# Attention rounds that norm and project the next chunk at once, with a reordered preparation, two sort keys, a shifted load and half stores

### Which function is being tuned?

```python
x = x + 0.5 * ffn(layernorm(x))       # first pass
x = x + attention(layernorm(x))
x = x + 0.5 * ffn(layernorm(x))       # second pass

def attention(x):                     # linear attention, 16 heads of 16
    q = k = elu(heads(x @ Wqk + bqk));  v = heads(silu(x @ Wv + bv));  u = silu(x @ Wu + bu)
    out = q @ (k.T @ v)               # per sequence and head
    return (u * layernorm(out, ln_g, ln_b)) @ Wo + bo

def ffn(h):
    shared = sigmoid(h @ sgw.T) * ((silu(h @ sg.T) * (h @ su.T)) @ sd.T)
    w = normalised top-8 of softmax(h @ router_w.T)
    return shared + sum over the 8 experts e of  w_e * ((silu(g_e) * u_e) @ down_e.T)
```

### What was edited?

- In `prepare`, the next chunk is transposed and routed ahead of the ranking and shared expert of the current one, and the statistics run two chunks ahead.
- The router sorts two keys rather than three per token, and the weights are normalised after sorting; the shared expert's gate is applied when its product is added.
- An attention round norms and projects chunk b+1 in the same round in which its products are added; the chain of small operations for the norms of chunk b's output and chunk b+1 runs without added rows between its steps, and the second pass's norms have a chain of their own. Adding products runs at most one and a half chunks ahead of the round, and no longer two and a half. The adding of the shared product and the sorting move by one round.
- The odd halves of `down` are loaded with one shifted DMA of nearly all of `down`, issued after the last normed chunk and the combination weights were stored, where four strided DMAs stood ahead of those stores.
- A block's product is stored in two halves, each when its own copy out of PSUM is done.

The core of the diff:

```diff
             def store(f, q, par):
                 b = 2 * q + par
                 n = f * NB + b
-                sp.wait_ge(ysa_ready, n + 1)
-                sp.wait_ge(ysb_ready, n + 1)
-                sp.dma_start(y_dram[bass.ds(b * BLK * P, BLK * P), :].rearrange("(t p) h -> p t h", p=P),
-                             ys[par].rearrange("p (t h) -> p t h", t=BLK)).then_inc(y_stored[par], 16)
+                for h, ready in enumerate((ysa_ready, ysb_ready)):
+                    sp.wait_ge(ready, n + 1)
+                    sp.dma_start(y_dram[bass.ds(b * BLK * P + h * 2 * P, 2 * P), :]
+                                 .rearrange("(t p) h -> p t h", p=P),
+                                 ys[par][:, h * 2 * H:(h + 1) * 2 * H].rearrange("p (t h) -> p t h", t=2)
+                                 ).then_inc(y_half_stored[2 * par + h], 16)
...
-            at_even = wd[I:P, :].rearrange("p (k u h two c) -> p k u h two c", k=KH, h=2, two=2, c=I)
-            odd = down[:, :].rearrange("p (k u h two c) -> p k u h two c", k=KH, h=2, two=2, c=I)
-            for k in range(KH):
-                for h in range(2):
-                    sp.dma_start(at_even[:, k, :, h, 0, :], odd[:, k, :, h, 1, :]).then_inc(odd_loaded, 16)
             store_xn(2 * NCH - 1)
             sp.wait_ge(comb_ready, 1)
             sp.dma_start(comb_dram, expo.rearrange("p j n -> p (j n)")).then_inc(comb_stored, 16)
+
+            sp.dma_start(wd[I:P, 0:E * H - I], down[:, I:E * H]).then_inc(odd_loaded, 16)
...
             def prepare():
                 apply_first(0)
                 xT_out(0)
+                apply_first(1)
                 for n in range(NCH):
                     logits_out(n)
+                    if n + 1 < NCH:
+                        xT_out(n + 1)
                     exp(n)
-                    if n + 1 < NCH:
-                        apply_first(n + 1)
-                        xT_out(n + 1)
+                    if n + 2 < NCH:
+                        apply_first(n + 2)
                     sT_out(n)
...
                 for b in range(NCH + 3):
+                    second = NCH + b - 2
+                    routes = 0 <= b - 2 < NCH
                     if b < NCH:
                         exp_tanh(b, TT - 1)
-                    if 0 <= b - 2 < NCH:
-                        xT_out(NCH + b - 2)
-                    if b + 1 < NCH:
-                        xaT_copy(b + 1)
+                    if routes:
+                        xT_out(second)
+                    if b < NCH:
+                        copy_out(kT_in_psum, b, mid_ps, lambda k: qT[:, k, :], qT_ready)
                     if 0 <= b - 1 < NCH:
                         oT_scaled(b - 1)
-                    if 0 <= b - 2 < NCH:
-                        logits_out(NCH + b - 2)
-                    if b < NCH:
-                        copy_out(kT_in_psum, b, mid_ps, lambda k: qT[:, k, :], qT_ready)
-                    if 0 <= b - 3:
-                        sT_out(NCH + b - 3)
-                    if 0 <= b - 2 < NCH:
-                        exp(NCH + b - 2)
+                    if routes:
+                        logits_out(second)
                     if b < NCH:
                         normed(b)
-                    if b + 2 < NCH:
-                        apply_a(b + 2)
+                    if b + 1 < NCH:
+                        apply_a(b + 1)
+                        xaT_copy(b + 1)
+                    if routes:
+                        exp(second)
+                    if b + 1 < NCH:
+                        exp_tanh(b + 1, 0)
+                        exp_tanh(b + 1, 1)
+                        u_tanh(b + 1, 0)
+                    if 0 <= b - 3:
+                        sT_out(second - 1)
                     if 0 <= b - 1 < NCH:
                         apply_second(b - 1)
                     if b + 1 < NCH:
-                        project_out(b + 1)
+                        exp_tanh(b + 1, 2)
+                        u_tanh(b + 1, 1)
...
             def slot_weights(n, c):
-                s0 = 15 * n
-                dve.wait_ge(weight_step, STEPS * n + 9)
-                for r, src in enumerate((e17, repl, key_lo)):
+                s0 = SORTS * n
+                dve.wait_ge(weight_step, STEPS * n + 8)
+                for r, src in enumerate((key_hi, key_lo)):
                     for j in range(TT):
...
+                dve.wait_ge(shared_step, 2 * n + 2)
                 nc.vector.tensor_tensor(act_s, act_s, lgs[:, :, E + 1 + I:RS], ALU.mult
-                                        ).then_inc(shared_step, 1)
-                dve.wait_ge(shared_step, 3 * n + 3)
-                nc.vector.tensor_tensor(act_s, act_s, sgate[:, 1, :, None].broadcast_to([P, TT, I]), ALU.mult
                                         ).then_inc(shared_gated, 1)
 
             def add_shared(n, c):
                 dve.wait_ge(s_down, n + 1)
-                for h in range(2):
-                    nc.vector.tensor_tensor(flat(c, h), flat(c, h), sy_ps[h][:, :], ALU.add
-                                            ).then_inc(x_shared, 1)
+                dve.wait_ge(shared_step, 2 * n + 2)
+                for j in range(TT):
+                    xc = x[:, c * TT + j, :]
+                    nc.vector.scalar_tensor_tensor(out=xc, in0=sy_ps[j // 2][:, j % 2 * H:(j % 2 + 1) * H],
+                                                   scalar=sgate[:, 1, j:j + 1], in1=xc, op0=ALU.mult, op1=ALU.add
+                                                   ).then_inc(x_shared, 1)
...
                 ln_stats(0, 0)
+                ln_stats(1, 1)
                 for n in range(NCH):
-                    if n + 1 < NCH:
-                        if n == 1:
-                            dve.wait_ge(x_rest_loaded, 16)
-                        ln_stats(n + 1, n + 1)
                     router_top(n)
                     if n:
                         add_shared(n - 1, n - 1)
+                    if n + 2 < NCH:
+                        if n == 0:
+                            dve.wait_ge(x_rest_loaded, 16)
+                        ln_stats(n + 2, n + 2)
                     router_weights(n, n)
                     shared_gate(n)
                     ranks(n, n)
...
-                    cols = []
-                    if 0 <= s - 2 < NCH:
-                        cols += range(0, TT)
-                    if s < NCH:
-                        in_stats(s)
-                        cols += range(TT, 2 * TT)
-                    if 0 <= s - 3:
-                        second_stats(s - 3)
-                        cols += range(2 * TT, 3 * TT)
+                def deviations(chain, cols):
+
                     dve.wait_ge(a_bn, stats_of[0])
-                    dve.wait_ge(newton, NEWTON * s)
+                    dve.wait_ge(newton, NEWTON * (chain - 1))
...
+                def norms(c):
+
+                    first, last = 0 if c else TT, 2 * TT if c < NCH else TT
+                    if c:
+                        dve.wait_ge(xa_ready, c)
+                    if c >= 2:
+                        dve.wait_ge(o_ready, c - 1)
+                    deviations(input_chain(c), range(first, last))
+
+                def second_norms(c):
+
+                    second_stats(c)
+                    if c:
+                        dve.wait_ge(xn_ready, NCH + c)
+                    deviations(second_chain(c), range(2 * TT, 3 * TT))
...
                 combine_to(FULL)
-                norms(0, False)
-                combine_to(2 * FULL)
-                norms(1, False)
-                project_rows(0)
-                combine_to(2 * FULL + FULL // 2)
+                in_stats(0)
+                norms(0)
+                combine_to(FULL + FULL // 4)
+                rows(0, 0)
+                rows(0, 1)
+                u_rows(0, 0)
+                rows(0, 2)
+                u_rows(0, 1)
+                combine_to(FULL + FULL // 2)
                 for b in range(NCH + 3):
                     second = NCH + b - 2
                     routes = 0 <= b - 2 < NCH
                     if b < NCH:
                         rows(b, TT - 1)
+                    if 0 <= b - 3 < CHUNKS[1]:
+                        slot_weights(second - 1, b - 3)
+                    combine_to((b + 2) * FULL)
+                    if b < NCH:
+                        mask_kv(b)
+                    if b + 1 < NCH:
+                        in_stats(b + 1)
                     if 0 <= b - 1 < NCH:
                         gate_out(b - 1)
-                    combine_to((b + 2) * FULL + 3 * FULL // 4)
                     if b < NCH:
-                        mask_kv(b)
+                        out_stats(b)
+                        norms(b + 1)
                     if 0 <= b - 1 < NCH:
                         add_product(b - 1)
                     if routes:
                         router_top(second)
-                    dve.wait_ge(a_stats, aggregated[0])
-                    if b < NCH:
-                        out_stats(b)
```

(136 more changed lines are left out.)

69 lines of the change are left out of this document (31 added, 38 removed).

### What did one profiled run look like?

How to read it: one execution, slowest core, us unless ns; L and a number is a source line. 1 busy time by engine, 2 the same in 40 slices (tenths; PEclk the granted TensorE clock), 3 DMA queues, 4 the chain that set the end, 5 groups by cost and what they waited for, 6 DMA issues and landing times.

```text
span 1943.4 us, 30968 instructions
## 1 busy us (share of the span) xinstructions
PE 1514.4 (78%) x8322; PEld 1090.9 (56%) x8323; DVE 1078.0 (55%) x3272; ACT 667.7 (34%) x1328; POOL 1063.3 (55%) x1139
## 2 busy tenths in 40 slices
PE   5868699999999323566667763879999999898880
PEld 5643388888888202243444441368888888444440
DVE  5889644444444445467776655934344443566664
ACT  3429544444444111233333324924444444000000
POOL 2100277777777477777730000067777774777776
PEclk8769899999999656788888866989999999899995
DMA  6600166666666433333310073046666665444334
GB/s 254 174 12 1 38 198 200 207 202 205 205 203 205 128 104 104 105 112 109 111 52 11 23 248 69 1 143 206 203 203 202 208 201 179 123 121 116 116 116 126
DMA packets 154565, 269.35 MB, mean 139 GB/s; under 512 B 29111, under 2 KB 116090, under 8 KB 153213
## 3 DMA queue, kind: packets, MB, share of 16 engines
q0 software_dynamic: 52224, 142.68, 25.2%
q1 hardware_dynamic: 102268, 125.86, 20.9%
HBM read 176.05 MB, written 92.41 MB: 138 GB/s over the span
## 4 chain that ended last, share of the span: by engine, by line
PE 53%; DVE 21%; issue 8%; POOL 8%; DMA 6%; ACT 2%; SPq 2%; DVEq 0%; POOLq 0%; ACTq 0%
PE bank L1467 15%; PE bank L1448 14%; PE bank L1429 7%; DVE work L987 6%; PE bank L1458 4%; POOL wd L531 4%; DMA work<-y_dram,pos_u 4%; POOL work L531 3%; PE bank L1346 3%; PE bank L1524 2%; DVE x L1074 2%; DVE work L990 2%; PE bank L1564 2%; SPq L436 2%; DVE o_st L1114 1%
## 5 line engine op out<-in xcount | busy, mean ns | idle before, releaser
L517 POOL DMA_INDIRECT work<-xn_dram,idx x608 | 574.9, 946 | 601.0 <-DVE idx L1020 397.4
L531 POOL DMA_INDIRECT wd<-y_dram,pos_u x256 | 258.0, 1008 | 97.8 <-issue 63.1
L1467 PE MATMUL bank<-wd,work 64*128 x1216 | 302.7, 389 | 2.2 <-ACT work L621 1.8
L1448 PE MATMUL bank<-wgu,work 128*128 x2432 | 300.0, 277 | 2.2 <-DVE work L1026 1.9
L1448 PEld LDWEIGHTS bank<-wgu,work 128*128 128x128 f32 x2432 | 286.6, 194 | 3.6 <-issue 3.6
L531 POOL DMA_INDIRECT work<-y_dram,pos_u x224 | 213.6, 954 | 87.7 <-issue 54.5
L1033 DVE SCALAR_TENSOR_TENSOR work<-work,bank 128x256 f32<-128x256 f32 x152 | 64.0, 421 | 334.6 <-ACT work L616 334.6
L1467 PEld LDWEIGHTS bank<-wd,work 64*128 64x128 f32 x1216 | 215.3, 186 | 54.2 <-issue 27.6
L1429 PE MATMUL bank<-ident,work 128*128 128x128 f32 x1216 | 160.0, 275 | 23.4 <-DMA work<-xn_dram,idx 23.4
L1041 DVE COPY work<-bank 128x512 f32<-128x512 f32 x152 | 105.1, 691 | 127.4 <-PE bank L1467 127.4
L1524 PE MATMUL bank<-wgu 128*128 128x512 f32 x128 | 79.2, 751 | 116.1 <-DVE wgu L1207 114.2
(11 more groups left out here) (195 smaller groups left out, 1884.5 us busy)
## 6 DMA issues: line engine op xcount, KB each, us to landing
y_dram<-work SPq DMA_DIRECT2D x152, 512.0 KB, 3.3
wgu<-in_gate_up SPq DMA_DIRECT2D x8, 2048.0 KB, 10.3
work<-xn_dram,idx POOLq DMA_INDIRECT x608, 3.8
xn_dram<-work SPq DMA_DIRECT2D x16, 512.0 KB, 3.2
wd<-in_down SPq DMA_DIRECT2D x4, 2048.0 KB, 24.0
wd<-y_dram,pos_u POOLq DMA_INDIRECT x256, 2.8
result<-x SPq DMA_DIRECT2D x8, 512.0 KB, 3.3
work<-y_dram,pos_u POOLq DMA_INDIRECT x224, 2.8
```

Source lines behind the costliest of these rows:

```text
L517: nc.gpsimd.indirect_dma_start(out=xg[t % RING], out_offset=None, in_=xn_dram, in_offset=bass.IndirectOffsetOnAxis(ap=idx[:, t:t + 1], axis=0)
L531: nc.gpsimd.indirect_dma_start(out=yb[f][i % ring], out_offset=None, in_=y_dram, in_offset=bass.IndirectOffsetOnAxis(ap=pos_u[:, at_col:at ...
L1448: i = nc.tensor.matmul(gu_ps[par][:, t * P:(t + 1) * P], eT[par][:, k, t * P:(t + 1) * P], wgu4[:, k, bass.DynSlice(e, 2, step=2), :], sta ...
L1467: i = nc.tensor.matmul(y_ps[t // 2][:, (t % 2) * H:(t % 2 + 1) * H], aT[par][0:I, t * P:(t + 1) * P], wd4[0:I, :, bass.DynSlice(e, 2, step ...
```

### What were the times without the change?

| what | value |
|---|---|
| time, median of 3 runs | 1943.73 us (1942.27 to 1945.26) |
| the profiled execution, its own time | 1945.44 us |
| its span in the trace | 1943.4 us |
| busy PE / DVE / ACT / POOL | 1514.4 / 1078.0 / 667.7 / 1063.3 us |
| chain that ended last | PE 53%, DVE 21%, issue 8%, POOL 8%, DMA 6%, ACT 2%, SPq 2% |

### Faster or slower?

Faster: a run takes 2.4% less time than it did.

The changed kernel takes 1897.51 us, the median of 4 runs from 1891.25 to 1899.70, where the kernel before took 1943.82. The ratio is 0.9757, 95% interval 0.9731 to 0.9782: 2.4% faster, about 46 us. The profiled execution took 1899.70 us, its span is 1898.0.

A forecast was written before the change was run, and what follows sets the result against it. It took PE to bound the expert stages and unchanged gathers to pace the end, so it priced three places: 1943.7 - 64 - 20 - 12 = about 1848 us. It predicted 1846 us, range 1808 to 1885.

The forecast's parts named there:

- All three terms: Forecast savings in three places: attention minus 64 us, the wait behind it minus 20 us, preparation minus 12 us.
- Attention: Attention stage: first projection 39 us earlier, about 25 us over five middle rounds, tail unchanged; minus 64 us.
- The first step: Start of attention: first projection needs one chunk of gathers, not two, so about 708 us instead of 747, 39 us earlier.
- The prediction's own terms: Start of attention's first projection: 40 us for one chunk's gathers, some 14 us for store, norm, transposes and copies.
- The second step: Attention's rounds with gathers: 42 to 44 us instead of 48.85, about 25 us back over the five middle rounds.
- The floor: Attention's rounds with gathers: 32 gathers at 1.25 us each set a least length of 40 us.
- The third step: End of attention: the tail after the last gather stays as it was, with no gain.
- The wait behind attention: Behind attention: last normed chunk's store ahead of the shifted load removes nearly all 21.87 us of DVE idling; minus 20 us.
- The preparation: Preparation rounds: 12.3 us instead of 13.84, from saved sorts, one gating step and early routing; minus 12 us over eight.
- The half stores: Storing a block's product in two halves: worth under 1 us.

### Why was the prediction wrong?

The forecast was 1846 us (range 1808 to 1885), the kernel took 1897.51: the direction was right and the gain 46 us and not 97. All three terms were too large, and one had the wrong sign.

**The main cause of the gain is that attention's rounds run one chunk of gathered products closer behind the gathers.** With that undone alone, one chunk more added ahead of every round and the new order kept, the kernel took 1925.62 us, and 28 of the 46 us were gone. Most of the 18 us that were left is the other part, the shifted load behind the stores: alone, on the kernel before, it gave 1932.44 us, 11.5 us less.

**Attention, forecast minus 64 us, measured minus 33.** The forecast was 39 us for an earlier first projection, 25 us for shorter rounds, and nothing for the tail behind the last gather. Each of these three steps failed.

The first step took the first projection to start at 747 us before, and at 708 us in the changed kernel. The timeline of the kernel before shows what starts at 747 (PE, line of the projections, idle time and its releaser in brackets; the first two lines are the halves of the first chunk's projection, the last two those of the second's):

```profile
710.80 3.78 PE L1524 MATMUL bank<-wgu 128*128 128x512 f32 x4 [0.69 <-ACT wgu L658]
...
747.02 3.78 PE L1524 MATMUL bank<-wgu 128*128 128x512 f32 x4 [27.47 <-DVE wgu L1207]
...
776.48 1.88 PE L1524 MATMUL bank<-wgu 128*128 128x512 f32 x4
...
803.63 3.69 PE L1524 MATMUL bank<-wgu 128*128 128x512 f32 x4 [20.48 <-DVE wgu L1207]
```

and of the changed kernel, the start of the first chunk's projection and the two halves of the second's:

```profile
711.32 3.78 PE L1536 MATMUL bank<-wgu 128*128 128x512 f32 x4 [0.69 <-ACT wgu L667]
...
758.94 3.78 PE L1536 MATMUL bank<-wgu 128*128 128x512 f32 x4 [0.69 <-ACT wgu L667]
...
768.44 1.98 PE L1536 MATMUL bank<-wgu 128*128 128x512 f32 x4
```

The first projection starts at 711 us in both. What stood at 747 was its second half, held 27.47 us by VectorE, which was adding the second chunk. In the second chunk the first half starts 17.5 us earlier in the changed kernel, and the second half, which VectorE no longer holds, 35.2 us: near the 39 of the sum, by another way. (The prediction's own terms, 650 + 40 + 14, give 704 us and not 708, and its forecast lies 2 us below its sum; neither matters beside the rest.)

The second step was the length of the rounds, forecast as 42 to 44 us with gathers, on a floor of 40 us for 32 gathers of 1.25 us; they took 44.5 to 47.8. The floor was too low: the 1.25 us left out 14.6 us of gaps that the profile puts down to VectorE. One behind another, the gathers took 42.0 us a chunk in the kernel before and 44.0 in the changed one, where one takes 1071 ns in the mean and no longer 1008. The rest is VectorE's: behind 850 us it waits for no gather any more, and a round of 47.8 us has it busy for 40.0. What was counted as a gain, no adds between a norm's steps, was none: VectorE's busy time in attention rose from 297.1 to 309.1 us. That two chains of norms with nothing between their steps, some 2.5 us each in a round, in place of one chain filled with adds, make up much of it, is read from the timeline and was not tried.

The third step was "the tail after the last gather stays". It is the tail that shrank. In both kernels GpSimd runs the gathers one behind another, never more than about 0.3 us apart; here the first and the last of the kernel before:

```profile
654.68 0.95 POOL L531 DMA_INDIRECT wd<-y_dram,pos_u  x1 [20.15 <-DMA y_dram<-work]
...
989.30 1.09 POOL L531 DMA_INDIRECT wd<-y_dram,pos_u  x1 [0.30 <-issue]
```

and of the changed kernel:

```profile
655.30 0.94 POOL L538 DMA_INDIRECT wd<-y_dram,pos_u  x1 [19.08 <-DMA y_dram<-work]
...
1006.15 0.94 POOL L538 DMA_INDIRECT wd<-y_dram,pos_u  x1 [0.30 <-issue]
```

Attention divides there, in us, worked out from the timelines (the last kernel has the changed kernel's attention untouched, and shows how far two traces of it differ):

| kernel | first gather to end of the last | from there to the last mixing |
|---|---|---|
| before | 335.7 | 137.5 |
| changed | 351.8 | 89.2 |
| changed, one chunk more added ahead | 348.0 | 119.3 |
| changed, adds at a quarter of their width | 326.7 | 77.0 |
| changed, adds behind the masking | 342.6 | 104.5 |
| changed, old order of the preparation | 347.9 | 86.5 |

An earlier projection can't bring the last gather forward, since the gathers never waited for one. With the tail kept, 64 us less would have needed the last gather to end at some 926 us, and 256 gathers of the forecast's own 1.25 us last until 975. What running closer behind the gathers gives is fewer rounds left when they end: minus 48.3 us. Against it stand 16.1 us of longer gathers; with 1.0 us less before the first of them, that is the minus 33.2.

The gathers got longer beside VectorE's adds. In the changed kernel eight of the 256 took over 2 us, and all eight ran beside 8 to 16 adds without a gap between them, as here:

```profile
779.86 5.23 DVE L1093 SCALAR_TENSOR_TENSOR x<-wd,w,x 128x256 f32<-128x256 f32 x13
...
781.86 4.05 POOL L538 DMA_INDIRECT wd<-y_dram,pos_u  x1 [0.30 <-DVE x L1093]
```

With the adds cut to a quarter of their width, in runs as long, no gather took over 1.71 us, and the mean fell from 1071 to 973 ns. Attention shrank by 37.4 us, 25.1 of them while the gathers ran and 12.3 behind them. So VectorE's adds set the rounds in two ways, by its own time and by lengthening the gathers; what each is worth is not separated, and through what the gathers get longer stays open. The place of the adds counts too: moved within the round, behind the masking, they cost 9 us (1906.56).

**The wait behind attention, forecast minus 20 us, measured minus 13.3.** The mechanism was right: SyncE's 46.09 us of issuing strided loads stood ahead of the store. The size was off, because the sum took the store to land as soon as it is issued. It stands behind 12.6 MB of weight reloads in the same queue, and took 35.3 us to land, so that 7.83 of the 21.87 us of VectorE's idle time remain. With the store and the combination weights' store issued ahead of the reloads it landed in 2.9 us, the idle time was gone and the kernel took 1887.32 us. The Trainium skill, "DMA: Bandwidth & Descriptors", section "Queues, rings and completion order", says that each DMA engine takes the descriptors of a ring in their order. The trace agrees: 35.3 us behind the reloads, 2.9 us ahead of them.

**The preparation, forecast minus 12 us, measured plus 2.7.** The prediction took 1.5 us off each of eight rounds for less work on VectorE and the next chunk's routing done early. But PE was as full as VectorE (11.76 and 11.93 us busy of 13.84), and the new order puts the next chunk's transposes and routing ahead of the ranking that VectorE waits for. VectorE's longest waits in the preparation, in the kernel before:

```profile
DVE top L799 <- ACT work L570: 22.8, 8, 10.2
```

and in the changed kernel (us in total, times, longest):

```profile
DVE work L905 <- PE bank L1377: 16.9, 5, 3.9
DVE top L811 <- ACT work L577: 11.0, 1, 11.0
```

The early routing did take away seven of the eight waits for the router's logits, but the ranking (L905) now waits 16.9 us. With the old order put back alone, and the two keys and the later gating kept, the first positions started 8.2 us earlier and the kernel took 1887.66 us. So the keys and the gating were worth 5 us, and the order cost more than that.

**The half stores, forecast under 1 us.** From the last product of the second experts to its landing in memory 3.9 us passed before and 3.1 after: small, as said; they were not tried alone.

Sum: plus 1.6 up to the end of the first experts, minus 33.2, minus 13.3, minus 0.5 behind: minus 45.4 us, the difference of the two spans.

The adds at a quarter width show one thing more. They took 278 ns in the mean, the full ones 478, so four times fewer elements saved 42%, not 75%; attention's VectorE work fell by less than the 8 us a round that were expected. The Trainium skill, "VectorE: DVE Perf Modes", section "The TRN2 errata — SBUF-src ops pay a fixed extra latency per instruction", says that a fixed latency is paid per instruction, so that many small tiles each pay it. The trace agrees: 278 against 478 ns.

### What carries over to other kernels?

Where a stream of transfers feeds a loop without a gap, an earlier start of the loop can't end it sooner: count the stream's pace with every gap, and price what is left to do when its last item has landed. A transfer's wait is not over when its issue is moved up; ask what lies ahead of it in its queue, and put a small store that others wait for ahead of large loads that nobody needs yet. Before pricing a stage's start by a window, find in the timeline what the instruction at its edge really is and who released it, and compare like with like, a first half with a first half.

### What did the runs show of the hardware?

Issuing four DMAs of 512 KB, in 256-byte pieces, kept SyncE's queue busy for 46.09 us; one DMA of 4080 KB in long rows was issued in 0.47 us, and landed in 37.2 us behind the reloads.

Indirect gathers of GpSimd were slowed beside adds of VectorE: beside unbroken runs of full-width adds (128x256, float32) single gathers took up to 4.17 us, where most take 0.95; beside adds of 128x64 none took over 1.71 us.

In two rounds of the changed kernel's preparation 60 matmuls each kept PE busy for 10.62 us at a granted clock of 0.87, and for 14.12 us at 0.61, which is nearer to 1.2 than to 2.4 GHz. Rounds in the new order vary between 0.61 and 0.87, while the old order holds 0.74 to 0.77 from the second round on. What makes them vary stays open, and with means of 0.73 and 0.74 it isn't shown to cost time.
